# GpSimd's order of work in a fused attention and expert kernel: masks first in each loop slot, gathers ahead of scatters in the last tiles, scaling of the differences all on VectorE

## The diff under test

In each loop slot GpSimd does the four masks first, then the differences and the copy of the values, then the gather of tile j + 3, then the scatter of tile j. In the first slots, where the masks alternate with scatters of slot numbers, these move with the masks. In the tail, the gather of tile j + 3 and the scatter of tile j read the row numbers in place, without a copy; GpSimd waits for the landing of the scatter of tile j - 1 only after the gather of tile j + 3 has been issued, and the scatter of tile j is issued without waiting for its landing. The four additions of projected batches come one tile earlier in the order and ahead of that tile's scatter. Both halves of the differences are scaled on DVE.

```diff
--- before.py
+++ after.py
@@ -572,22 +572,28 @@
                 pool.tensor_tensor(column(ssq, i + 0)[:, :, r // 2, :].unsqueeze(3), sq[:, :, :, 0:1],
                                    sq[:, :, :, 1:2], ALU.add).then_inc(ssq_done, 1)
 
+            def gather_rows(tokens, q):
+                pool.indirect_dma_start(out=xg[:, q, :], out_offset=None, in_=xn_rows,
+                                        in_offset=bass.IndirectOffsetOnAxis(ap=tokens, axis=0)
+                                        ).then_inc(gathered[q], 16)
+
             def gather(j, r):
                 if not (isinstance(j, int) and j < 2):
                     pool.wait_ge(xT_ps, j - 1)
                 ix.done(pool.tensor_copy(idx[:, r, :], column(token_i[:, :].unsqueeze(2), j)))
                 ix.wait()
                 pool.sem_inc(pool_on, 1)
-                pool.indirect_dma_start(out=xg[:, r % 2, :], out_offset=None, in_=xn_rows,
-                                        in_offset=bass.IndirectOffsetOnAxis(ap=idx[:, r, :], axis=0)
-                                        ).then_inc(gathered[r % 2], 16)
+                gather_rows(idx[:, r, :], r % 2)
+
+            def scatter_add(tokens, q):
+                pool.indirect_dma_start(out=sums, out_offset=bass.IndirectOffsetOnAxis(
+                    ap=tokens, axis=0), in_=ybuf[:, q, :], in_offset=None,
+                    compute_op=ALU.add).then_inc(added, 16)
 
             def add_rows(j, r):
                 pool.wait_ge(y_ready, j + 2)
                 pool.sem_inc(pool_on, 1)
-                pool.indirect_dma_start(out=sums, out_offset=bass.IndirectOffsetOnAxis(
-                    ap=idx[:, r, :], axis=0), in_=ybuf[:, r % 2, :], in_offset=None,
-                    compute_op=ALU.add).then_inc(added, 16)
+                scatter_add(idx[:, r, :], r % 2)
                 pool.wait_ge(added, 16 * j + 16)
                 pool.sem_inc(rows_free, 1)
 
@@ -609,8 +615,10 @@
                     pool.wait_ge(sums_in, 16 * 2)
                     gather(0, 0)
                     gather(1, 1)
-                if not in_head(i):
-                    gather(tile_of(i, r) + 3, (r + 3) % 4)
+                for v in range(KB):
+                    mask(i, r, v)
+                    if in_head(i) and r < 3:
+                        scatter_slots(2)
                 if r % 2 == 0 and not (in_head(i) and r == 0):
                     difference(i + (r - 2) // 4, (r - 1) % 4)
                 if r % 2 == 0 and not (in_tail(i) and r == 2):
@@ -619,35 +627,32 @@
                         pool.sem_inc(pool_on, 1)
                     g = 2 * i + r // 2 + 1
                     pool.tensor_copy(v_unit[:, (r // 2 + 1) % 2, :, :, 0:VW], column(v_all, g)).then_inc(v_ready, 1)
-                for v in range(KB):
-                    mask(i, r, v)
-                    if in_head(i) and r < 3:
-                        scatter_slots(2)
                 if in_head(i) and r == 3:
                     gather(2, 2)
                 if not in_head(i):
+                    gather(tile_of(i, r) + 3, (r + 3) % 4)
                     add_rows(tile_of(i, r), r)
 
             unit_loop(pool, slot)
             pr.before, pr.n = 8 * (LAST + 1) - 4, 0
             ix.before, ix.n = 4 * (LAST + 1), 0
             for j in TAIL_TILES:
-                r = j % 4
                 if j + 3 < NT:
-                    gather(j + 3, (j + 3) % 4)
+                    pool.wait_ge(xT_ps, j + 2)
+                    gather_rows(token_i[:, j + 3:j + 4], (j + 3) % 2)
                 if j == TAIL_TILES[0]:
                     difference(LAST, 3)
-                if j == TAIL_TILES[1]:
-                    for b in range(B):
-                        pool.wait_ge(norms_ready, b + 1)
-                        scale_pair(pool, b, 1).then_inc(dn_ready[1], 1)
-                add_rows(j, r)
-                b = j - TAIL_TILES[5]
+                if j > TAIL_TILES[0]:
+                    pool.wait_ge(added, 16 * j)
+                    pool.sem_inc(rows_free, 1)
+                b = j - TAIL_TILES[4]
                 if 0 <= b < B:
                     pool.wait_ge(proj_read, KB * (b + 1))
                     pool.dma_start(sums[b * T:(b + 1) * T].rearrange("(t p) d -> p t d", p=P),
                                    proj_rows[:, b * KB:(b + 1) * KB, :], accum_op=ALU.add).then_inc(proj_added, 16)
                     pool.wait_ge(proj_added, 16 * (b + 1))
+                pool.wait_ge(y_ready, j + 2)
+                scatter_add(token_i[:, j:j + 1], j % 2)
 
         @block.scalar
         def _(act):
@@ -1007,7 +1012,8 @@
                 e.then_wait(dve.tensor_scalar(rms[:, b, :], rms[:, b, :], -0.5 * c, 1.5 * c, ALU.mult, ALU.add))
                 dve.tensor_tensor(rinv[:, b, :], rinv[:, b, :], rms[:, b, :], ALU.mult).then_inc(norms_ready, 1)
                 dve.wait_ge(norms_ready, b + 1)
-                scale_pair(dve, b, 0).then_inc(dn_ready[0], 1)
+                for k in range(KC):
+                    scale_pair(dve, b, k).then_inc(dn_ready[k], 1)
 
             for j in TAIL_TILES:
                 if j + 2 < NT:
```

## What the kernel has to compute

```python
xn = _layernorm(x, axis=-1)
# attention: 16 heads, q1/k1/q2/k2 of 8, v of 16
q1, k1, q2, k2, v = jnp.split(xn @ Wqkv, [C, 2 * C, 3 * C, 4 * C], axis=-1)
diff = _causal_sdpa(q1, k1, v) - lam * _causal_sdpa(q2, k2, v)
diff = (1.0 - LAMBDA_INIT) * diff / jnp.sqrt(jnp.mean(diff * diff, axis=-1, keepdims=True) + EPS)
attn = diff.transpose(0, 2, 1, 3).reshape(Bx, Tx, Cfull) @ Wproj
# experts: 8, hidden 512, two for each token
gate = softmax(xn @ Wg + bg); topv, topi = top_k(gate, 2)
h = gelu(gelu(xn @ W1[e] + b1[e]) @ W2[e] + b2[e])
ffn = sum over the two experts of topv * (h @ W3[e] + b3[e])
out = x + attn + ffn
```

## Where the time went without the edit

| | |
|---|---|
| time, median of 3 runs | 778.85 us (774.72 to 786.24) |
| the profiled execution's own time | 783.63 us |
| its span | 781.8 us |
| TensorE (PE) busy | 637.3 us, 82% |
| VectorE (DVE) busy | 377.7 us, 48% |
| ScalarE (ACT) busy | 378.3 us, 48% |
| GpSimd (POOL) busy | 310.3 us, 40% |
| mean granted TensorE clock | 0.899 of full |
| chain that ended last, by engine | PE 49%, DMA 16%, POOL 11%, issue 10%, DVE 5%, ACT 4% |

### Its profile

The page is one execution under the profiler, slowest core; times in us unless marked ns, Lnnn a source line. Parts: engine busy times, 40 slices in busy tenths (PEclk is TensorE's granted clock), DMA queues, the critical chain, the costliest instruction groups (busy, mean ns, idle before and its releaser), DMA issues.

```text
span 781.8 us, 16815 instructions
## 1 busy us (share of the span) xinstructions
PE 637.3 (82%) x4894; PEld 440.3 (56%) x4895; DVE 377.7 (48%) x1534; ACT 378.3 (48%) x782; POOL 310.3 (40%) x453
## 2 busy tenths in 40 slices
PE   2997246679798989889898899989988887799591
PEld 1553111247565757556566656656566567798590
DVE  4757725546545656455565645655555114122000
ACT  1431303347756657576566756667656643122120
POOL 6432276642434343443434344344443443322221
PEclk9998555579989999999999999999999999799887
DMA  5785783044536544453544546444463454356654
GB/s 169 251 258 198 251 297 69 23 128 113 154 88 193 135 119 117 121 157 111 176 121 115 132 121 184 128 122 122 121 174 109 106 138 156 100 174 177 159 109 128
DMA packets 80780, 113.87 MB, mean 146 GB/s; under 512 B 8219, under 2 KB 49147, under 8 KB 80662
## 3 DMA queue, kind: packets, MB, share of 16 engines
q1 hardware_dynamic: 68694, 100.58, 41.6%
q0 software_dynamic: 10944, 12.49, 10.1%
q10 hardware_dynamic: 1104, 0.32, 0.2%
HBM read 90.82 MB, written 26.43 MB: 150 GB/s over the span
## 4 chain that ended last, share of the span: by engine, by line
PE 49%; DMA 16%; POOL 11%; issue 10%; DVE 5%; ACT 4%; SPq 1%; POOLq 1%; ACTq 1%; DVEq 0%
PE bank L1095 11%; DMA sums<-ybuf,idx 10%; PE bank L1146 9%; PE bank L1163 8%; PE bank L1136 5%; PE bank L1056 4%; PE bank L1072 4%; ACT pt L716 3%; DMA xg<-xn_rows,idx 3%; POOL slot_rows L545 3%; PE bank L1177 2%; POOL pt L553 2%; POOL squares L569 2%; DMA sums<-x_all 2%; DVE masked_scores L806 1%
## 5 line engine op out<-in xcount | busy, mean ns | idle before, releaser
L806 DVE CUSTOM_DVE_ANT_0 masked_scores<-bank,mask_row 128x128 bf16<-128x128 f32 (+3 forms) x512 | 224.9, 486 | 110.6 <-PE bank L1056 110.3
L716 ACT ACTIVATE pt<-bank 128x512 f32<-128x512 f32 x320 | 173.7, 594 | 161.4 <-PE bank L1072 161.3
L1146 PE MATMUL bank<-hT,weights 128*128 128x128 f32 x1248 | 175.6, 291 | 0.0
L1146 PEld LDWEIGHTS bank<-hT,weights 128*128 128x128 f32 x1248 | 156.5, 200 | 21.0 <-issue 20.9
L588 POOL DMA_INDIRECT sums<-ybuf,idx x39 | 62.6, 1605 | 198.8 <-DVE ybuf L959 183.6
L1095 PE MATMUL bank<-pt,v_unit 128*32 128x512 f32 (+3 forms) x1024 | 95.3, 519 | 45.5 <-POOL pt L553 45.4
L726 ACT ACTIVATE hT<-bank,b12T 128x128 f32<-128x128 f32 x312 | 86.0, 379 | 80.4 <-PE bank L1146 74.4
L1095 PEld LDWEIGHTS bank<-pt,v_unit 128*32 128x32 f32 x1024 | 32.4, 123 | 99.2 <-POOL pt L553 59.6
L553 POOL TENSOR_SCALAR_AFFINE_SELECT pt<-pt 128x512 f32<-128x512 f32 x128 | 77.5, 638 | 15.5 <-ACT pt L716 15.4
L1072 PE MATMUL bank<-q_ring,k_ring 51*128 51x384 bf16 (+3 forms) x512 | 66.7, 320 | 20.1 <-ACT pt L716 17.7
L1136 PE MATMUL bank<-xT,weights 128*128 128x128 f32 x624 | 80.7, 283 | 0.0
(11 more groups left out here) (150 smaller groups left out, 610.5 us busy)
## 6 DMA issues: line engine op xcount, KB each, us to landing
weights<-in_L_ffn_W SPq DMA_DIRECT2D x39, 1024.0 KB, 6.7
weights<-in_L_ffn_W SPq DMA_DIRECT2D x47, 512.0 KB, 3.7
q_ring<-q_stack SPq DMA_DIRECT2D x64, 96.0 KB, 5.6
k_ring<-k_stack SPq DMA_DIRECT2D x64, 96.0 KB, 5.7
q_stack<-weights SPq DMA_DIRECT2D x8, 384.0 KB, 3.3
k_stack<-weights SPq DMA_DIRECT2D x8, 384.0 KB, 3.3
x_all<-in_L_attn_x SPq DMA_DIRECT2D x4, 512.0 KB, 8.3
q_stack<-weights SPq DMA_DIRECT2D x8, 256.0 KB, 3.3
```

Source lines behind the costliest of these rows:

```text
L716: act.activation(pt[:, g, s, :], B_BANKS[s][:, :], ACT.Exp, scale=SCALE).then_inc(exp_done, 1)
L806: ins = dve.tensor_tensor_reduce(out=masked_scores[:, s, at:at + w], in0=A_BANKS[s][:, at:at + w], in1=mask_row[:, T - w:T], scale=1.0, sc ...
L1146: mm = pe.matmul(L_BANKS[1][:, c * P:(c + 1) * P], w2_now[:, q, k * H + c * P:k * H + (c + 1) * P], hT[0][:, q, k, :], start=(k == 0), sto ...
```

## Measured

Change in run time: -5.1%.

| | before | changed |
|---|---|---|
| all four runs | 780.07 us (774.72 to 786.24) | 747.64 us (738.79 to 756.90) |
| median of the comparable runs | 780.07 us (all four) | 740.62 us (738.79 and 742.45) |
| ratio, 95% interval | | 0.949 (0.936 to 0.962) |
| span of the profiled execution | 781.8 us | 751.0 us |
| values of the last attention unit start (PE) | 629.96 us | 610.10 us |

Two of the changed kernel's four runs, 752.83 us (the profiled one) and 756.90 us, were in a slow state, more than 1.5% above the fastest and at a lower granted clock (0.906 and 0.903 against 0.917 and 0.915), so the ratio, and every median from here on, is taken from fast runs alone.

A forecast was written before the change was run, and what follows sets the result against it. PE was taken to set the loop's pace, held by waits for GpSimd's masks, and in the tail by waits for gathers. Loop 28 us plus tail 19 us made 47 us off 778.85: 732 us, range 718 to 746.

The forecast's parts named there:

- Masks are the loop's limit: Loop: PE sets the pace but waits in every second slot for GpSimd's masks, 31.5 us in 13 slots; nearly all should go.
- The loop gives 28 us: Loop: with masks first, 28 us of PE's 31.5 us wait is saved; new ScalarE waits or a late scatter return the rest.
- what moves behind the masks ends early enough: Loop: the moved work ends about when layer 3's rows are ready, so the scatter is issued hardly later.
- The tail gives 19 us: Tail: gathers no longer queue behind scatters and additions; layer 3's end to last scatter falls from 62 to about 43 us.
- PE's own work, 43 us: Tail: five tiles (37 us less 2 for the last), two projections of 3.5 us, 1 us for a turn and the issue.
- All scaling on DVE: Tail's start: scaling both halves on DVE delays a tile some 3 us but frees the gather behind: even, or 1 us won.
- The way to the other side: Loop: gather ahead of scatter delays its landing, masks late by 1 us or so every slot; 785 us, chance of slower 0.01.

The follow-up runs named there:

- an execution of 729.25 us: Profiled execution of the changed kernel with the loop's gather put right behind the masks, ahead of the differences; median 730.10 us, ratio 0.937 to the kernel before.

## Looking back

### Why the prediction was right in direction and too large in size

The main cause: in the loop PE no longer waits for GpSimd's masks. That wait was 31.5 us between 190 and 632 us, and it is gone; with the loop's new order alone the kernel went from 778.55 to 753.74 us, ratio 0.967 (0.958 to 0.975). The second cause is the tail, where gathers no longer queue behind every scatter: with the new tail alone it went to 765.06 us, ratio 0.981 (0.975 to 0.986). Together these are 38.3 us; the whole change measured 39.5 us by the medians (780.07 to 740.62 us), ratio 0.949 (0.936 to 0.962). The forecast was 732 us, 47 us less than before, with a range of 718 to 746 us. The term that was too large is the tail's.

- **Masks are the loop's limit: right.** PE's values waited for masks that stood behind a gather and the differences. Moved ahead of them, the masks come as soon as ScalarE's exponentials do, and no wait for them is left in the loop.
- **The loop gives 28 us: about right, but by two errors that offset each other.** The run of the loop alone gave 24.8 us, and the stretch from tile 0's rows to tile 27's, 447.8 us before, took 25.5 us less in the changed kernel's trace and 33 to 35 us less in two shorter executions with the same loop (741.2 us with part of the scaling put back on GpSimd, 737.6 us without the additions).
  - What was priced at nothing and cost time is the gather. The forecast said that what moves behind the masks ends early enough; it looked at the scatter only. The gather is issued 4.6 us after the last mask ends, at a time when the weight loads keep the DMA engines busy, so it lands after a median of 5.7 us where it had taken 2.8 us. PE then waited 14.3 us for gathers in 10 slots. With the gather put right behind the masks, ahead of the differences, it took 6.3 us to land but was waited for no more, and the kernel took 730.1 us instead of 740.6 us.
  - What was left out and gave time is PE's clock. A wait for masks cost more than its length, since the matmuls behind it ran in part at the lower clock: after one of 3.0 us the values took 4.05 instead of 2.4 us. From 190 to 590 us the mean granted clock was 0.96 before, 0.98 in the changed kernel's trace, 0.99 in the two shorter executions and 1.00 with the gather right behind the masks. As an estimate, the 0.04 by which the clock was short of full before is worth 16 us over these 400 us. With the 31.5 us of waits that makes 47.5 us, close to the 48.4 us by which the loop shrank (447.8 to 399.4 us) where the waits for masks and for gathers are both gone. For the changed kernel's trace, 31.5 us less 14.3 us for gathers plus 8 us for the clock make 25 us, of the 25.5 us measured.
- **The tail gives 19 us: over-sized.** The run of the tail alone gave 13.5 us, and three traces with this tail 10.0 to 15.0 us (10.9 in the changed kernel's). The step that failed is the one that took PE's own work, 43 us, for the stretch from the rows of tile 33 to the last scatter: it took 56.2 us (682.52 to 738.68), and 53.3 and 53.6 us in two other executions with this tail, against 62 us before. GpSimd still does scatter, wait, addition, wait for each of four tiles in a row, and the two additions issued near a layer 2 weight load lasted 8.5 and 10.8 us, not the 6 us of before. The last gather was issued only behind them: PE waited 8.0 us for it (6.2 and 6.6 us in the two others), and the 32 matmuls of layer 2 behind the wait took 6.0 us, not 3.6 us, for the most part at the lower clock. Wait and slower matmuls are 10.5 us of the 13.2 us missed. Without the additions the wait was gone and the last three tiles took 22.6 us, against 32.8 us here and 30.2 us in an execution of 729.25 us. Another 1.8 us are in the last tile, taken as 5.4 us because no layer 1 stands behind it: it took 7.2 us, since layer 3 waits 1.4 us for ScalarE's results there.
- **Having the additions one tile earlier: no effect that can be seen.** Put back by one tile, 742.5 us against 740.6 us.
- **All scaling on DVE, "even, or 1 us won": not settled.** The forecast put the delay of a tile at some 3 us; DVE turned to the rows of tile 32 after 11.7 us instead of 10.0 us, and PE's wait there rose from 4.2 to 5.9 us. With the second half of the scaling put back on GpSimd the time was 747.3 us, ratio 0.958 (0.949 to 0.966), which the runs can't separate from the changed kernel's.
- **The way to the other side** was a scatter made late by the gather ahead of it, so that the masks wait again. It didn't come: no wait of PE for masks is left in the loop. Its core, that a GpSimd transfer may land much later than in the trace of before, is what happened, to the gathers and the additions.

### What to carry to other kernels

When an instruction that starts a transfer is moved, its landing time moves with it: read what else the DMA engines do at the new place, not the landing time at the old one. An engine that feeds the bottleneck should do first what is needed now, then start transfers, and only then do work that nobody waits for soon. A wait of TensorE can cost more than its length: look at the granted clock behind it. And a stretch is as short as PE's work only if the serial chain of every helper engine, with its waits for landings, is shorter too; sum that chain per tile as well.

### What the runs showed of the hardware

- The same indirect gather of 128 rows landed 2.8 us after its issue (2.7 to 3.0, 25 of them) in the loop of before, at a DMA share of 0.19 in the one looked at. In the changed kernel's loop it took a median of 5.7 us (up to 7.0) at shares of 0.59 to 1.05, and 2.8 us the one time that the share was 0.32. The gather shares its engines with the weight loads. The Trainium skill (DMA: Bandwidth & Descriptors, Queues, rings and completion order) says that each DMA engine takes the queues that have work for it in turn, a packet at a time; the trace agrees in so far as the landing time doubled beside full queues. The order of the packets itself wasn't looked at, and no run changed the loads alone.
- An accumulating transfer of 512 KB into memory took 5.8 to 6.4 us when no layer 2 weight load was issued within 2.5 us of its own issue, and 7.5 to 12.3 us in the eight cases where one was (over the traces of five kernels). This is read from the traces; no run changed the loads alone.
- After PE had been idle for 8.0 us, 32 equal matmuls took 6.0 us where they take 3.6 us otherwise, and the granted clock over those 7 us was 0.58, so for the greater part the lower of the two levels, 1.2 GHz. The Trainium skill (TensorE: Matmul & The Clock Gate, Part 1: The HAM clock gate) says that the throttled state is the default and activity releases it; the trace agrees, with 2.5 us lost behind the wait.
- Waits of PE in the loop of before, 31.5 us in 13 slots and none longer than 4.1 us, went with a mean granted clock of 0.96 from 190 to 590 us; with no wait for masks or gathers left it was 1.00 there.
